# A two-layer graph network over an 8192 x 8192 adjacency: casting DMAs, and one bf16 tile for mask and code

**Trace summary.** The page is one execution under the profiler, slowest core; times in us unless marked ns, Lnnn a source line. Parts: engine busy times, 40 slices in busy tenths (PEclk is TensorE's granted clock), DMA queues, the critical chain, the costliest instruction groups (busy, mean ns, idle before and its releaser), DMA issues.

```text
span 1750.7 us, 28094 instructions
## 1 busy us (share of the span) xinstructions
PE 1633.4 (93%) x8631; PEld 671.2 (38%) x8711; DVE 1348.2 (77%) x1766; ACT 1202.2 (69%) x1107; POOL 69.1 (4%) x64
## 2 busy tenths in 40 slices
PE   2089999999999999999999999999999999999996
PEld 1022222222222222222232222222222225999996
DVE  8999989997989898989898989898989103222233
ACT  4468888888888888888888888888888884000000
POOL 3100000000000000000000000000000000000000
PEclk7589999999999999999999999999999999999998
DMA  7887867685758675867586758675865320988780
GB/s 283 332 311 259 300 240 281 226 299 214 274 214 299 233 275 212 299 234 273 211 298 233 275 210 300 240 270 211 291 240 188 121 96 13 362 281 280 244 271 19
DMA packets 115381, 425.02 MB, mean 243 GB/s; under 512 B 11088, under 2 KB 11088, under 8 KB 82272
## 3 DMA queue, kind: packets, MB, share of 16 engines
q1 hardware_dynamic: 109408, 409.10, 64.8%
q0 software_dynamic: 3104, 10.55, 1.9%
q10 hardware_dynamic: 2784, 4.29, 0.7%
HBM read 350.34 MB, written 73.47 MB: 242 GB/s over the span
## 4 chain that ended last, share of the span: by engine, by line
PE 77%; issue 18%; DVE 3%; ACT 1%; POOL 0%; DVEq 0%; DMA 0%; POOLq 0%; ACTq 0%
PE ps L882 54%; PE ps L854 12%; PE ps L860 9%; DVE cand L468 2%; ACT accT L708 1%; PE ps L834 0%; DVE best L472 0%; PE ps L846 0%; PE ps L912 0%; POOL mom L322 0%; ACT prob L692 0%; DVE edge L459 0%; DMA x_d<-ya 0%; PE ps L839 0%; DVEq L468 0%
## 5 line engine op out<-in xcount | busy, mean ns | idle before, releaser
L882 PE MATMUL ps<-prob,ent 128*65 128x512 f32 x2048 | 989.9, 606 | 7.3 <-ACT accT L708 6.8
L692 ACT ACTIVATE prob<-ps,t_lo 128x1024 f32<-128x1024 f32 x512 | 568.0, 1109 | 121.1 <-PE ps L860 120.4
L682 ACT ACTIVATE ps<-s_bc,t_hi 128x1024 f32 (+1 forms) x512 | 572.3, 1118 | 86.2 <-issue 26.1
L882 PEld LDWEIGHTS ps<-prob,ent 128*65 128x65 f32 x2048 | 240.1, 137 | 424.5 <-issue 418.3
L472 DVE TENSOR_TENSOR best<-best,cand 128x2048 int16<-128x2048 int16 x256 | 315.7, 1233 | 8.9
L459 DVE TENSOR_SCALAR edge<-adjb 128x2048 fp8e4<-128x2048 int32 x256 | 313.5, 1224 | 0.2 <-DVE mean_e L584 0.2
L456 DVE TENSOR_SCALAR off<-adjb 128x2048 int32 (+1 forms) x240 | 293.0, 1221 | 23.9 <-PE ps L860 23.1
L854 PE MATMUL ps<-off,negbig 128*128 (+1 forms) x945 | 288.1, 380 | 5.2 <-issue 1.8
L943 PE MATMUL ps<-adjb,off 128*128 128x129 f16 x4096 | 238.2, 221 | 7.4 <-issue 7.4
L943 PEld LDWEIGHTS ps<-adjb,off 128*128 128x128 fp8e4 x4096 | 236.8, 98 | 7.8 <-issue 7.7
L468 DVE TENSOR_SCALAR cand<-off,code 128x1024 int16 (+1 forms) x512 | 238.1, 507 | 0.0
(11 more groups left out here) (110 smaller groups left out, 412.6 us busy)
## 6 DMA issues: line engine op xcount, KB each, us to landing
adjb<-adj_t SPq DMA_DIRECT2D x256, 1024.0 KB, 4.9
edges<-edge SPq DMA_DIRECT2D x256, 256.0 KB, 2.2
off<-edges SPq DMA_DIRECT2D x64, 1024.0 KB, 7.2
s_bc<-s_row POOLq DMA_DIRECT2D x8, 512.0 KB, 5.0
x_d<-x POOLq DMA_DIRECT2D x8, 260.0 KB, 2.4
adjb<-x_d SPq DMA_DIRECT2D x8, 260.0 KB, 3.8
off<-ent_t SPq DMA_DIRECT2D x1, 2048.0 KB, 7.9
off<-x_t SPq DMA_DIRECT2D x1, 2048.0 KB, 20.0
```

Of the source, the lines that this page charges most:

```text
L682: A.activation(score[t % 2], s_bc[:, bass.ds((b % 2) * IB, IB)], ACT.Relu, scale=REST, bias=t_hi[:, bass.ds(jt, 1)]).then_inc(relu_in, 1)
L692: A.activation(prob[:, t % 2, :], score[t % 2], ACT.Exp, bias=t_lo[:, bass.ds(jt, 1)]).then_inc(prob_in, 1)
L882: ins = M(sums[:, h * HALF:(h + 1) * HALF], ent[:, jt, :], prob[:, t % 2, h * HALF:(h + 1) * HALF], start=fresh and t == 0, stop=True, ski ...
```

**Timings so far.**

| What | Value |
|---|---|
| Time, median of 3 | 1756.49 us (1752.54 to 1757.83) |
| Span of the profiled execution | 1750.7 us, 28094 instructions |
| TensorE (PE) busy | 1633.4 us, 93% |
| VectorE (DVE) busy | 1348.2 us, 77% |
| ScalarE (ACT) busy | 1202.2 us, 69% |
| GpSimd (POOL) busy | 69.1 us, 4% |
| Adjacency load, 1024 KB, x256 | 4.9 us from issue to landing (median) |
| Edge store, 256 KB, x256 | 2.2 us |
| ScalarE's masks (line 758), 16 of 128x2048 | 30.5 us in all |

**Reference program.**

```python
# x (8192, 64), adj (8192, 8192) int32 of 0 and 1, about 16 ones in a row
def layer0(x, ent, adj, W, a):                  # attention over the entities
    scores = ((x @ W) @ a[:64, 0])[:, None] + ((ent @ W) @ a[64:, 0])[None, :]
    e = where(scores > 0, scores, 0.2 * scores)
    e = where(adj > 0, e, -9e15)
    return elu(softmax(e, axis=1) @ ent + x)
def layer1(x, adj, weight, bias):               # mean over neighbours
    a = (adj == 1).astype(x.dtype)
    x1 = a @ x / sum(a, axis=1, keepdims=True)
    return concatenate([x1, x], axis=1) @ weight + bias
x = layernorm(x + layer0(x, ent, adj, W, a))
x = layernorm(x + layer1(x, adj, weight, bias))
```

**Change tried.** Loads and stores of the stream move from SyncE to GpSimd, whose DMAs cast: int32 to bf16 on the way in, bf16 to fp8 on the way out. The adjacency buffer has six slots in place of four. The mask tile `off` now holds 1.0 where there is no edge and otherwise the entity's code, a small integer read as bf16, and `best` is a running minimum over it. SyncE takes over the small transfers. The loops of layer 0 are written out on all engines.

```diff
-BIG = float(2 ** 50)
+BIG = float(2 ** 30)
-CODES = 32480.0
+CODES = 8000.0
...
-        adjb = sb("adjb", [P, PAIRS, PW], I32)
-        edge = sb("edge", [P, PAIRS, PW], FP8)
-        cand = sb("cand", [P, PW], I16)
-        best = sb("best", [P, PW], I16)
+        adjb = sb("adjb", [P, SLOTS, PW], BF16)
+        edge = sb("edge", [P, PAIRS, PW], BF16)
+        best16 = sb("best16", [P, IB], BF16)
+        best = sb("best", [P, PW], BF16)
...
-            def stream(o, first):
-
-                for k in range(PAIRS):
-
-                    sp.wait_ge(pair_done, o * PAIRS + (k + 1))
-                    sp.dma_start(whole(edges[bass.ds(o * PAIRS + k, 1)]), edge[:, k, :].bitcast(I16))\
-                      .then_inc(edge_st[k], 16)
...
-                    sp.dma_start(adjb[:, k, :], whole(adj_t[bass.ds(o * PAIRS + (k + PAIRS), 1)]))\
-                      .then_inc(adj_ld[k], 16)
...
+            def load_adj(q):
+
+                pool.dma_start(adjb[:, q % SLOTS, :], adj_t[q]).then_inc(adj_ld[q % SLOTS], 16)
+
+            for q in range(SLOTS):
+                load_adj(q)
 
             pool.wait_ge(ld_x, 16)
             pool.wait_ge(wa_in, 1)
...
+            def stream(q):
+
+                pool.wait_ge(pair_done, q + 1)
+                pool.dma_start(edges[q].bitcast(FP8), edge[:, q % PAIRS, :]).then_inc(edge_st[q % PAIRS], 16)
+                if q + SLOTS < PAIRS_ALL:
+                    load_adj(q + SLOTS)
+
+            for q in range(PAIRS_ALL):
+                stream(q)
+                b, at_pair = divmod(q, OPB * PAIRS)
+                if b >= 2 and at_pair == 1:
+                    power(b - 2)
...
-                    if own:
-                        V.tensor_scalar(pair, adjb[:, k, :], 0.0, None, ALU.is_le).then_inc(off_in, 1)
...
-                    V.tensor_scalar(edge[:, k, :], adjb[:, k, :], 1.0, None, ALU.is_equal,
-                                    saturate=False).then_inc(pair_done, 1)
...
-                        V.tensor_scalar(cand[:, n * IB:(n + 1) * IB], tile_off, 0.0,
-                                        code[:, bass.ds(jt, 1)], ALU.is_equal, ALU.mult).then_inc(cand_in, 1)
-
-                    dve.wait_ge(cand_in, o * OCT + (k + 1) * PAIR)
-                    V.tensor_tensor(best[:], best[:], cand[:], ALU.max).then_inc(best_up, 1)
...
+                        V.tensor_scalar(off[:, at_ + n * IB:at_ + (n + 1) * IB], adjb[:, q % SLOTS, n * IB:(n + 1) * IB],
+                                        0.0, code[:, jt:jt + 1], ALU.is_le, ALU.max).then_inc(off_in, 1)
...
+                    V.tensor_scalar(edge[:, k, :], adjb[:, q % SLOTS, :], 1.0, None, ALU.is_equal).then_inc(pair_done, 1)
...
+                    V.tensor_tensor(best[:], best[:], off[:, at_:at_ + PW], ALU.min).then_inc(best_up, 1)
...
-            make_off(0)
-            make_off(1)
...
-            with pe.Fori(0, last) as b:
+            for b in range(last):
                 unit(b, 1, (b + 1, 0, 0))
                 unit(b + 1, 0, (b + 1, 1, 0))
```

More of the change, by code:

```diff
@@ L53 @@
 RING = 6
+SLOTS = 6
+PAIRS_ALL = OCTS * PAIRS
+NONE2 = 0x3F803F80
 PW = PAIR * IB
@@ L107, in gnn_program @@
         top = sb("top", [P, IT], BF16)
+        codei = sb("codei", [P, TILES], I16)
         shift = sb("shift", [P, IT], F32)
@@ L135, in gnn_program @@
                  for v in range(OPB)]
-        x16_all = adjb[:, 0:3, :].rearrange("p a b -> p (a b)")[:, 0:TILES * XW // 2].bitcast(F16)\
+        x16_all = adjb[:, :, :].rearrange("p a b -> p (a b)")[:, 0:TILES * XW].bitcast(F16)\
             .rearrange("p (b t w) -> p b t w", b=BLOCKS, t=IT)
-        best16 = cand[:, 0:IB]
         agg = ent[:, 0:18, :].rearrange("p a b -> p (a b)")[:, 0:9 * XU].rearrange("p (t w) -> p t w", t=9)
@@ L170, in gnn_program @@
         sbc_ld = sem("sbc_ld")
-        adj_ld = [sem(f"adj_ld{k}") for k in range(PAIRS)]
+        adj_ld = [sem(f"adj_ld{k}") for k in range(SLOTS)]
         edge_st = [sem(f"edge_st{k}") for k in range(PAIRS)]
         off_in = sem("off_in")
-        edge_due = sem("edge_due")
-        cand_in = sem("cand_in")
         best_up = sem("best_up")
@@ L193, in gnn_program @@
         relu_in = sem("relu_in")
-        relu_due = sem("relu_due")
         score_in = sem("score_in")
@@ L206, in gnn_program @@
         x1_st = sem("x1_st")
-        x1_free = sem("x1_free")
         e2_ld = [sem(f"e2_ld{v}") for v in range(OPB)]
@@ L256, in _, with load_s, load_x, store_x1 @@
             sp.dma_start(bias_s[:], bias1.to_broadcast([P, F])).then_inc(ld_1, 16)
-            def stream(o, first):
-                for k in range(PAIRS):
-                    sp.wait_ge(pair_done, o * PAIRS + (k + 1))
-                    sp.dma_start(whole(edges[bass.ds(o * PAIRS + k, 1)]), edge[:, k, :].bitcast(I16))\
-                      .then_inc(edge_st[k], 16)
-                    if first:
-                        sp.wait_ge(off_in, o * PAIRS + (k + 1))
-                    sp.dma_start(adjb[:, k, :], whole(adj_t[bass.ds(o * PAIRS + (k + PAIRS), 1)]))\
-                      .then_inc(adj_ld[k], 16)
[L271 to L277, removed]
+            def load_s(b):
+                sp.dma_start(s_bc[:, (b % 2) * IB:(b % 2) * IB + IB],
+                             s_row.rearrange("(b t) p -> b (t p)", b=BLOCKS)[b:b + 1, :]
+                             .to_broadcast([P, IB])).then_inc(sbc_ld, 16)
+            def load_x(b):
+                sp.dma_start(xblk[:].rearrange("p t f -> p (t f)"),
+                             x_t.rearrange("p (b n) -> b p n", b=BLOCKS)[b]).then_inc(xblk_ld, 16)
+            def store_x1(b):
+                sp.wait_ge(x16_in, b + 1)
+                sp.dma_start(x16_d[b], x16[:, :, :].rearrange("p t w -> p (t w)")).then_inc(x16_st, 16)
+                sp.dma_start(x1_d[b], ya[:, :, :].rearrange("p t f -> p (t f)")).then_inc(x1_st, 16)
+            sp.wait_ge(srow_tile, 1)
+            sp.dma_start(s_row, s_rows[:, :]).then_inc(srow_out, 16)
+            sp.wait_ge(srow_out, 16)
+            load_s(0)
+            sp.wait_ge(rows_ld, 2 * 16)
+            load_s(1)
+            load_x(0)
+            for b in range(1, BLOCKS):
+                if b >= 2:
+                    store_x1(b - 2)
+                    load_x(b - 1)
+                if b + 1 < BLOCKS:
+                    sp.wait_ge(oct_done, b * OPB)
+                    load_s(b + 1)
+            store_x1(BLOCKS - 2)
+            load_x(BLOCKS - 1)
             for b in range(BLOCKS):
@@ L287, in _ @@
                         edge_load(sp, 0, v)
+                    store_x1(BLOCKS - 1)
+                if b == 0:
+                    sp.wait_ge(pair_done, PAIRS_ALL)
                 sp.wait_ge(x16_st, 16 * (b + 1))
@@ L350, in _ @@
                                x_all[:, :, 1:2].rearrange("p t o -> p (t o)"), ALU.add).then_inc(s_in, 1)
[L352 to L380, removed]
+            def stream(q):
[8 more added lines that the diff above has]
+                    power(b - 2)
+            power(BLOCKS - 2)
             power(BLOCKS - 1)
-            store_x1(BLOCKS - 1)
             pool.wait_ge(x1_st, 16 * BLOCKS)
@@ L399, in clear_best @@
             def clear_best(b):
-                V.memset(best[:].bitcast(I32), 0).then_inc(best_clear, 1)
+                V.memset(best[:].bitcast(I32), NONE2).then_inc(best_clear, 1)
                 dve.wait_ge(best_clear, b + 1)
@@ L435, in _ @@
             link(V.reciprocal(small[:, 6:7], small[:, 5:6]), prep)
-            link(V.scalar_tensor_tensor(small[:, 9:10], small[:, 5:6], CODE0 - 1.0, small[:, 3:4],
+            link(V.tensor_scalar(small[:, 7:8], small[:, 5:6], -1.0, None, ALU.mult), prep)
+            link(V.scalar_tensor_tensor(small[:, 9:10], small[:, 5:6], CODE0 + 1.0, small[:, 2:3],
                                         ALU.mult, ALU.add), prep)
-            link(V.tensor_scalar(small[:, 7:8], small[:, 9:10], -1.0, None, ALU.mult), prep)
@@ L439, in _ @@
-            link(V.tensor_scalar(code[:], t_lo[:], small[:, 3:4], small[:, 6:7], ALU.add, ALU.mult), prep)
-            link(V.tensor_scalar(code[:], code[:], CODE0, None, ALU.add), prep)
+            link(V.tensor_scalar(code[:], t_lo[:], -1.0, small[:, 2:3], ALU.mult, ALU.add), prep)
+            link(V.tensor_scalar(code[:], code[:], small[:, 6:7], CODE0, ALU.mult, ALU.add), prep)
+            link(V.tensor_copy(codei[:], code[:]), prep)
+            link(V.tensor_copy(code[:], codei[:].bitcast(BF16)), prep)
@@ L441, in _, with sweep_a @@
             link(V.tensor_scalar(t_hi[:], t_lo[:], REST, None, ALU.mult), prep)
             V.tensor_scalar(t_lo[:], t_lo[:], SLOPE, None, ALU.mult).then_inc(t_in, 1)
-            def sweep_a(o, c, oo, ring_free, first=False, own=True):
+            def sweep_a(o, c, oo, ring_free, first=False):
                 for k in range(PAIRS):
+                    q = o * PAIRS + k
                     if ring_free:
                         dve.wait_ge(score_in, (o - RING) * OCT + (k + 1) * PAIR)
```

(62 more changed lines are left out.)

19 lines of the change are left out of this document (removed).

**After the run.** The kernel now needs 1.6% more time.

The changed kernel takes 1782.54 us, the median of three runs (1779.96 to 1784.44), against 1756.49 us before: a ratio of 1.0157, with a 95% interval of 1.0132 to 1.0182. It is slower by 26 us.

The account below looks back on a forecast made before the run. The prediction took TensorE to bound layer 0, with VectorE's savings moving the end by nothing and the start, about 91 us as before, summing to 0, 5 us either way. It forecast 1755 us, range 1743 to 1785 us.

Parts of the forecast that it names:

- the sum for the start: Start of layer 0: first unit's maximum known at about 91 us, where the old sweep also ended; 0, 5 us either way.
- the step that nothing but the start could move the end: Whole kernel: VectorE's savings lie behind TensorE and move the end by nothing; what can move it is the start.
- TensorE bounds layer 0, and VectorE's savings move the end by nothing.: Layer 0: TensorE busy 395.97 of 400 us, about 5.3 us a pair; VectorE's savings move the end by nothing.
- VectorE's pair falls from 4.7 to 3.5 us or less.: VectorE's sweep in layer 0: a pair of tiles costs 4.7 us before the change and 3.5 us or less after.
- In the busy start a pair takes 3.6 us, 1.25 MB at 340 GB/s.: Start of layer 0: each pair's loads and stores move 1.25 MB at 340 GB/s, 3.6 us a pair.
- After the row scores ten more pairs must come: Start: six pairs precede GpSimd's row scores, ended at 50.28 us; ten more must come before the first unit's maximum.
- The terms, 50.3 + 36 + 5 us: Start: row scores end at 50.28 us, ten pairs 36 us, landing 5 us, plus one VectorE pass: about 91 us.
- If a casting pair took 6 us, above TensorE's 5.3 us, layer 0 would follow the transfers and the time be 1935 us.: Layer 0, strongest way to slower: GpSimd's casting transfers need 6 us a pair, time about 1935 us; no separate chance given.

**Why the prediction was wrong.**

The forecast was 1755 us, no change, from 1743 to 1785 us; the kernel took 1782.54 us against 1756.49 us before, a ratio of 1.0157. What failed is the sum for the start, which was put at 0 and was 16.3 us, and the step that nothing but the start could move the end, where 15.4 us more were lost.

**The main cause** is the start. The adjacency loads and edge stores moved to GpSimd, whose program computes the row scores (one attention term for each row of x: a multiplication and a sum over 64 columns) between the first six loads and the rest. It issued no transfer from 23.3 to 54.0 us (the row scores take the last 19.9 us of that), and TensorE began layer 0's matmuls on the exponentials at 118.8 us in place of 102.5 us. With the row scores computed by VectorE instead, and nothing else changed, TensorE began at 99.6 us and the kernel took 1762.93 us, 19.6 us less. That this is more than the 16.3 us lost probably has its reason in the kernel before, whose row scores held up VectorE too: in both kernels two VectorE instructions that take 0.9 us together elsewhere took 13.6 us beside GpSimd's row scores. No run moved the row scores in the kernel before, so this share is argued from the trace and not shown. Set beside the kernel before, the 16.3 us are 9.3 us until VectorE began its seventh pair, with the issues late and the stream slow to come up again, 3.4 us for the pace of the casting transfers behind it (3.71 us a pair in place of 3.19 us; with an fp8 edge tile, whose store needs no cast, 3.1 of these 3.4 us were gone), and 3.6 us between the unit's maximum and the first matmul.

**Second cause:** layer 1, which the diff does not touch, lost 9.8 us. TensorE's loop there paused twice at each turn (15.1 us in all) in place of once (7.4 us), with one matmul in between, and its matmuls took 2.1 us more. TensorE's layer 0 had been written out ahead of the loop. With TensorE's layer 0 as a loop again it paused once, layer 1's matmuls took 263.2 us in place of 271.5 us, and the kernel took 1775.40 us, 7.1 us less. With 32 idle instructions put ahead of the loop instead, the second pause went too, but the instructions cost nearly what that saved (1781.88 us). With both edits together it took 1755.76 us, a ratio of 1.0003 (0.9993 to 1.0014) to the kernel before, where the two gains summed give 1755.8 us.

**Third:** the last 5.6 us lie behind the last store. GpSimd's closing drain (its last instruction) takes 10.1 us in place of 4.3 us, and the program ends with it. With the edge stores issued by SyncE, from an fp8 edge tile, it took 4.9 us and the span ended 2.8 us after that store's issue, in place of 8.1 us.

Point by point:

- *TensorE bounds layer 0, and VectorE's savings move the end by nothing.* Right. VectorE lost 419 us of work; from the first to the last matmul on exponentials layer 0 is 3.2 us shorter, some 1 us of which goes with TensorE's loop written out; where the other 2 us come from is open.
- *VectorE's pair falls from 4.7 to 3.5 us or less.* Right: 2 x 524 + 685 + 1215 ns are 2.9 us.
- *In the busy start a pair takes 3.6 us, 1.25 MB at 340 GB/s.* Right in size, 3.71 us, and partly by luck: that division gives 3.7 us, and the traffic left out a term. The casting store reads 512 KB to write 256 KB, so a pair moves 1.5 MB through the DMA engines. With the edge tile in fp8 and no cast in the store, their share in the middle fell from 0.81 to 0.70 and TensorE began 4.9 us earlier.
- *After the row scores ten more pairs must come, and the maximum is ready at about 91 us, as before; the sum is 0.* This step failed: it was 103.6 us against 90.9 us. The terms, 50.3 + 36 + 5 us, reach 91.3 us without the VectorE pass that was named beside them, some 3 us. And three of them were taken too kindly. The row scores began at 34.2 us and not 29.0 us, and ended at 54.1 us. VectorE had finished the minimum of four pairs by then, not of six; the fifth began at 57.9 us, so twelve were left. And the first pairs behind it came at 5.7 and 5.4 us, with VectorE waiting 3.1 and 2.7 us for stores, and the later ones at 3.71 us, where VectorE had set 3.19 us in the kernel before.
- *From the maximum to the first matmul nothing changes* (the forecast had no term for it). That way grew from 11.6 to 15.2 us. Two transfers of 3 KB that bring the softmax's shift to TensorE took 6.8 us from issue to the first matmul that needs them, in place of 3.5 us, beside casting transfers that kept the DMA engines at 1.08 of their time (0.34 before). Behind them the first tiles took 0.9 us longer, at a granted clock of 0.50 (114.4 to 118.8 us), TensorE at 1.2 GHz, where it had been 1.00 (96.2 to 102.5 us). With the row scores on VectorE the transfers still took 6.7 us, so moving them does not win this part back.
- *Only the start can move the end.* This failed as well. It took code that the diff leaves alone for time that stays. The loop of layer 1 cost 9.8 us and the end of the program 5.6 us, 15.4 us between them.
- *If a casting pair took 6 us, above TensorE's 5.3 us, layer 0 would follow the transfers and the time be 1935 us.* It didn't come: a pair took 3.71 us with full DMA engines, the DMA share was 0.81 in the middle, and TensorE was busy 396.55 of 400 us there.

On the pauses, the Trainium skill, "Runtime: NRT & Kernel Launch", section "Instruction fetch mechanics", says that an engine's program is fetched in blocks of 16 KiB, 256 instructions, in sequence, and that a taken branch to a block not held stalls for its fetch. The trace agrees: the queue of instructions moved 73 packets and 1.20 MB, 16.4 KB each, one of them lies in each pause, and shifting the loop by 32 instructions took the second pause away. By the page's rule the loop's head had come to lie a few instructions before the end of a block; its address was not read, so this is inferred from the single matmul between the pauses.

On the row scores, the Trainium skill, "SBUF — State Buffer", section "Who interferes with whom", says that VectorE, in its modes that use two ports, shares a pair of ports with GpSimd as an exclusive lock, which whoever issues first holds for the whole instruction. The trace agrees: the first of the two VectorE instructions took 9.0 us and ended 0.3 us after GpSimd's multiplication of 9.8 us, the second 4.7 us and ended 0.3 us after the 4.5 us addition behind it. What GpSimd waited for in the 10.9 us before that multiplication (8.8 us in the kernel before, where it issued no stream) was not isolated, so it stays open whether this lock made it.

**What to carry to other kernels.**

When a stream of transfers moves to another engine, read what else stands in that engine's program: everything between two issues is now a gap in the stream, and at the start of this kernel, before the bottleneck had begun, the gap went to the end time. Small transfers on the path, here the softmax's shift, waited longer beside a stream that fills the DMA engines. Work taken off an engine that follows the bottleneck (here 419 us of VectorE) bought nothing, while the path before the bottleneck begins is short and serial, and time lost on it was lost at the end. And after loops are written out, look at the untouched loops behind them and at the last microseconds of the trace as well.

**What the runs showed of the hardware.**

- A turn of a long loop on TensorE cost one pause of 3.5 to 4.2 us, in which a block of instructions was fetched, and nearly twice that where the loop's head lay badly: 3.9 and 3.9 us with one pause, 4.1 + 3.5 and 4.2 + 3.4 us with two. Behind both double pauses TensorE ran at 1.2 GHz for a while, as in this window of the changed kernel, where the clock is 0.53 of full speed. It did so behind single pauses as well, though not behind all: in the kernel before the clock was 0.51 from 1632 to 1639 us, behind the second, and 1.00 from 1567 to 1574 us, behind the first.

```profile
1578.00:1589.00 11.00, 6.03 (x55) 5.87 (x56) 2.99 (x4) 0.62 (x1) 0.00 (x0) 0.53 0.27 98
```

- A semaphore increment in TensorE's program is not free: 32 in a row took 4.9 us, and the matmuls paused 4.3 us for them.
- A casting store from 512 KB of bf16 to 256 KB of fp8 loads the DMA engines more than a plain one of 256 KB: the share in the middle was 0.81 against 0.70. A casting load from 1 MB of int32 to 512 KB of bf16 showed no such surcharge (0.70 in all, against 0.72 before, when both were plain).
- Two transfers of 3 KB took 3.5 us from issue to use with the DMA engines at 0.34 of their time, and 6.8 us with them at 1.08.
- Two VectorE instructions that take 0.9 us together took 13.6 us beside GpSimd's multiplication and addition of 9.8 and 4.5 us.
- GpSimd's closing drain took 4.3 us with some 30 transfers issued by it, 4.9 us with 256 and 10.1 us with 512. What sets it is open.
- VectorE's comparison of bf16 takes 685 ns for 2048 elements where it writes bf16, and 1232 ns where it writes fp8, no less than the 1224 ns it took from int32.
